# Two products and a sum of the mode mixing moved from VectorE to GpSimd

**Profile.** One profiled execution on the slowest core, in us unless ns is written; L12 is line 12 of the kernel. 1 busy time (PEld: TensorE's weight loads), 2 busy tenths in 40 slices (PEclk: granted clock), 3 DMA queues, 4 the chain that ended last, 5 costly groups with the idle time before them and its releaser, 6 DMA issues.

```text
span 909.9 us, 19376 instructions
## 1 busy us (share of the span) xinstructions
PE 764.6 (84%) x7348; PEld 536.6 (59%) x7348; DVE 539.3 (59%) x1004; ACT 453.1 (50%) x890; POOL 79.8 (9%) x64
## 2 busy tenths in 40 slices
PE   5979999698878865999879899996787796778994
PEld 4748785355654543387767588653565453535883
DVE  5965446665656799526520624557566559954464
ACT  4843526415641777434358434462455238953541
POOL 0000000000100000004630000000011000000066
PEclk9989999889999989999989999997999999889998
DMA  8757000004970000013378900000089200000044
GB/s 239 241 235 292 1 1 3 0 0 77 164 135 0 14 1 1 1 48 138 151 246 292 392 1 2 2 1 0 2 157 170 47 1 3 1 1 1 1 175 196
DMA packets 41583, 78.09 MB, mean 86 GB/s; under 512 B 1424, under 2 KB 34448, under 8 KB 35088
## 3 DMA queue, kind: packets, MB, share of 16 engines
q1 hardware_dynamic: 39184, 60.03, 18.2%
q0 software_dynamic: 2304, 16.78, 10.1%
HBM read 56.61 MB, written 20.19 MB: 84 GB/s over the span
## 4 chain that ended last, share of the span: by engine, by line
PE 53%; issue 24%; DVE 15%; ACT 3%; POOL 3%; DMA 1%; POOLq 0%; DVEq 0%; SPq 0%; ACTq 0%
PE bank_v L682 3%; PE bank_v L511 3%; PE bank_a L479 3%; PE bank_v L762 3%; PE bank_a L534 3%; POOL big L1239 3%; PE bank_v L787 3%; PE bank_v L953 2%; PE bank_a L495 2%; PE bank_a L511 2%; PE bank_v L440 2%; PE bank_v L456 2%; DVE big L1674 2%; DVE bn L1571 2%; PE bank_a L806 2%
## 5 line engine op out<-in xcount | busy, mean ns | idle before, releaser
L1239 POOL TENSOR_TENSOR big<-big 128x512 f32<-128x512 f32 x44 | 63.1, 1460 | 338.1 <-DVE big L1740 338.1
L874 PE MATMUL bank_a<-cst,big 128*128 128x128 f32 x256 | 43.1, 309 | 27.4 <-DVE big L1674 25.9
L1740 DVE TENSOR_TENSOR big<-bank_a,big 128x512 f32<-128x512 f32 x64 | 40.9, 684 | 35.4 <-PE bank_a L985 35.1
L1232 POOL DMA_DIRECT2D big<-x x16 | 16.5, 1029 | 487.3 <-DVE big L1639 487.3
L1151 ACT ACTIVATE big<-bank_a,gs 128x512 f32<-128x512 f32 x64 | 38.8, 688 | 40.7 <-PE bank_a L495 40.7
L1643 DVE COPY h1w<-bank_v 128x512 f32<-128x512 f32 x64 | 43.4, 686 | 22.9 <-PE bank_v L787 22.9
L874 PEld LDWEIGHTS bank_a<-cst,big 128*128 128x128 f32 x256 | 31.8, 157 | 40.0 <-issue 21.0
L1117 ACT ACTIVATE za<-big 128x512 f32<-128x512 f32 x64 | 40.3, 630 | 27.0 <-DVE big L1555 13.0
L1220 ACT ACTIVATE big<-bank_v 128x512 f32<-128x512 f32 x48 | 28.7, 598 | 41.5 <-PE bank_v L953 41.5
L953 PEld LDWEIGHTS bank_v<-wgs,big 128*128 128x128 f32 x384 | 43.8, 192 | 9.1 <-issue 9.1
L953 PE MATMUL bank_v<-wgs,big 128*128 128x128 f32 x384 | 46.1, 278 | 0.0
(11 more groups left out here) (395 smaller groups left out, 1734.7 us busy)
## 6 DMA issues: line engine op xcount, KB each, us to landing
big<-x SPq DMA_DIRECT2D x16, 1024.0 KB, 16.8
big<-x POOLq DMA_DIRECT2D x16, 1024.0 KB, 8.2
out<-big SPq DMA_DIRECT2D x16, 1024.0 KB, 4.1
za<-x SPq DMA_DIRECT2D x16, 512.0 KB, 4.2
zb<-x SPq DMA_DIRECT2D x16, 512.0 KB, 4.3
head_tables<-big SPq DMA_DIRECT2D x1, 3328.0 KB, 29.2
big<-head_tables SPq DMA_DIRECT2D x1, 3328.0 KB, 11.8
col<-cols SPq DMA_DIRECT2D x1, 933.0 KB, 4.8
```

Source lines behind the costliest of these rows:

```text
L874: last = tr(A(n)[:, N * j:N * j + N], big2[:, at:at + N], ident)
L1239: tt(dst, dst, tile_rows(big1, g), ALU.add).then_inc(out_pool.sem, 1)
L1740: tt(tile_rows(big1, k), A(n)[:, :].rearrange("p (e n) -> p e n", e=2), tile_rows(big1, k), ALU.mult)\
```

**Timings so far.**

| | us |
|---|---|
| median of 3 runs | 910.94 (910.82 to 912.15) |
| the profiled execution, its own time | 911.62 |
| its span in the profile | 909.9 |
| TensorE busy (matmul) | 764.6 (84%) |
| VectorE busy | 539.3 (59%) |
| ScalarE busy | 453.1 (50%) |
| GpSimd busy | 79.8 (9%) |

**Reference program.**

```python
def spectral_conv(x, wr, wi, bias, out_hw):
    w = wr + 1j * wi
    xf = jnp.fft.rfft2(x, norm='forward')
    top = jnp.einsum('bixy,ioxy->boxy', xf[:, :, :h, :m2], w[:, :, :h])
    bot = jnp.einsum('bixy,ioxy->boxy', xf[:, :, H - h:, :m2], w[:, :, h:])
    ...
    return jnp.fft.irfft2(of, s=(Ho, Wo), norm='forward') + bias[:, None, None]

# _L0_conv_ref, after the attention
h0 = instance_norm(attn, norm2_w, norm2_b)
h1 = fno_layer(h0, mix_wr[0], mix_wi[0], mix_bias[0], mix_sw[0], mix_sb[0], (H, W), norm=True, act=True)
h2 = fno_layer(h1, mix_wr[1], mix_wi[1], mix_bias[1], mix_sw[1], mix_sb[1], (H, W), norm=True)
out = instance_norm(h2, mon_w, mon_b) + attn
```

**Patch.** GpSimd computes `real[0]` and `real[1]` and adds them, in both layers, once `hc` is complete. VectorE keeps seven instructions: four imaginary products, `real[2]`, `real[3]` and their sum. TensorE takes the sum of `real[2]` and `real[3]` fifth and GpSimd's sum sixth. The product itself becomes a function that both engines call.

```diff
-DVE_STEPS = 59
+DVE_STEPS = 57
...
+        def mixing_product(tt, layer, dst, i, part):
+
+            src = hc.rearrange("p (c g i) -> p c g i", c=CH, i=4)
+            at = COL["mix"].start + 256 * layer + 128 * part
+            w = col[:, at:at + 128].rearrange("p (c i o) -> p c i o", c=CH, i=4)
+            return tt(dst.rearrange("p (c g o) -> p c g o", c=CH, o=4), bc(src[:, :, :, i], 3, 4),
+                      bc(w[:, :, i, :], 2, 32), ALU.mult)
...
-        rows_ready, mixed, osq_ready = sig("rows_ready", 2), sig("mixed", 12), sig("osq_ready", 4)
+        mixed_pool = sig("mixed_pool", 2)
+        rows_ready, mixed, osq_ready = sig("rows_ready", 2), sig("mixed", 10), sig("osq_ready", 4)
...
+        pool_step = sig("pool_step", 4)
...
-                    for k, term in enumerate((imag[0], imag[1], imag[2], imag[3], real[0], real[2])):
-                        pe.wait_ge(mixed.sem, mixed.at(b, 6 * layer + k + 1))
+                    for k, term in enumerate((imag[0], imag[1], imag[2], imag[3], real[2], real[0])):
+                        if k < 5:
+                            pe.wait_ge(mixed.sem, mixed.at(b, 5 * layer + k + 1))
+                        else:
+                            pe.wait_ge(mixed_pool.sem, mixed_pool.at(b, layer + 1))
                         for u in range(2):
                             last = mm(V(n + u)[:, :], K("swap") if k < 4 else ident, term[:, 512 * u:512 * u + 512],
                                       start=k == 0, stop=k == 5)
...
             with pool.Fori(0, BATCH) as b:
+                def mix(layer):
+
+                    pool.wait_ge(vec_done.sem, vec_done.emptied(b, VU("hc" if layer else "rows", 1)))
+                    for i in range(2):
+                        ins = mixing_product(tt, layer, real[i], i, 0).then_inc(pool_step.sem, 1)
+                    pool.wait_ge(pool_step.sem, pool_step.at(b, 2 * layer + 2))
+                    tt(real[0], real[0], real[1], ALU.add).then_inc(mixed_pool.sem, 1)
+
+                mix(0)
                 for j in range(8):
                     pool.wait_ge(y_scaled.sem, y_scaled.at(b, 4 * (j + 1)))
                     pool.dma_start(big1[:, 2048 * j:2048 * j + 2048], x[b, :, 16 * j:16 * j + 16].rearrange("t h w -> t (h w)"),
                                         accum_op=ALU.add).then_inc(x_added.sem, 16)
+
+                mix(1)
...
                     for i in range(4):
-                        product(imag[i], i, 1).then_inc(mixed.sem, 1)
+                        mixing_product(tt, layer, imag[i], i, 1).then_inc(mixed.sem, 1)
                         if beside and i == 0:
                             beside()
-                    for i in (0, 2):
-                        product(real[i], i, 0)
-                        link(product(real[i + 1], i + 1, 0))
-                        tt(real[i], real[i], real[i + 1], ALU.add).then_inc(mixed.sem, 1)
+                    mixing_product(tt, layer, real[2], 2, 0)
+                    link(mixing_product(tt, layer, real[3], 3, 0))
+                    tt(real[2], real[2], real[3], ALU.add).then_inc(mixed.sem, 1)
```

**Effect.** Run time went up by 2.6%.

The kernel became slower: 934.07 us median (931.89 to 940.67, six runs) against 911.09 us (909.52 to 912.15) for the kernel before, a ratio of 1.0257 with a 95% interval of 1.023 to 1.0285, about 23 us. The profiled execution took 933.22 us with a span of 931.5 us, 21.6 us above the 909.9 us of before, at a mean granted clock of 0.939 (before 0.944).

A forecast was written before the change was run, and what follows sets the result against it. TensorE was taken to bound the four mixings; turn-taking adds 3.9 us to each first and 4.3 us to each second mixing, 16.4 us in all (927 us), discounted to 13 us: 924 us, range 911 to 937 us.

The forecast's parts named there:

- TensorE bounds the mixing, so VectorE's three instructions were worth almost nothing: Four mixings: TensorE's matmuls hold the chain; taking 14.6 us off VectorE gains at best 1.6 us in all.
- The engines take turns by whole instructions: Mixings: VectorE and GpSimd instructions with two SBUF inputs run alternately, so both engines' times add up.
- VectorE's and GpSimd's work one after the other, 16.2 us: Each mixing: VectorE's seven instructions (8.5 us) and GpSimd's three (7.7 us) need 16.2 us together.
- the estimated 2.6 us: Mixings: one GpSimd instruction of 128x1024, estimated from 1.28 us for 128x512; 7.7 us for its three.
- What TensorE had left behind them, 2.2 us for one term: End of each mixing: TensorE's last term, a sixth of its 13.22 us, follows both engines' work.
- 18.4 us was forecast for a mixing: First product to mixing's end: 18.4 us, against 14.5 us before in the first mixing and 14.1 us in the second.
- The second layer like the first: Second mixing: also 18.4 us, against 14.1 us before, so 4.3 us more; the first mixing 3.9 us more.
- The discount from 16.4 to 13 us: Four mixings: 16.4 us summed loss taken as 13 us, since some GpSimd time will not hold VectorE up.
- The clock elsewhere: Forecast named only late early products starving TensorE and keeping its clock low, which could make the loss more; no size given.

**Why the forecast of a slower kernel held, and which of its terms were off.**

**The main cause.** While GpSimd ran instructions that read two operands from SBUF, VectorE's instructions with two SBUF operands did not run beside them: the engines took turns, one whole instruction each. A VectorE product of 128x1024 fp32 takes 1.22 us and a GpSimd one 2.4 us where they do not hold each other up; beside each other they took 3.4 us each, wait included. In the first layer VectorE's seven instructions and GpSimd's three together took 14.7 us (196.04 less 181.33), where VectorE's ten had needed 11.7 us (192.55 less 180.86), and TensorE still had two terms, 3.70 us, to do behind them. In the second layer VectorE's first product and a 128x1 addition each waited for a GpSimd product, so TensorE began its terms 5.6 us after VectorE's first product and not 1.7 us. The four mixings each became 4.0 to 4.7 us longer: 17.2 us of the 21.6 us between the profiled executions. With GpSimd's three instructions left out the kernel took 911.63 us beside 913.02 us for the one before; with them kept and the second operand of VectorE's products read from PSUM, 914.85 us.

**TensorE bounds the mixing, so VectorE's three instructions were worth almost nothing: right.** The forecast allowed 1.6 us at best. Without GpSimd's work the four mixings took 55.8 us, before 56.5 us, so 0.75 us was there to win.

**The engines take turns by whole instructions: right.** It was read from a single VectorE addition of 128x512 that took 1.18 us beside GpSimd work and 0.68 us at the least elsewhere, and from the spread of both engines' durations. The Trainium skill says the same in "SBUF — State Buffer", section "Who interferes with whom": a VectorE instruction with two SBUF inputs contends with a GpSimd instruction that reads SBUF, and whoever issues first holds the shared ports for its whole instruction while the other is blocked. The trace agrees: VectorE's second product, issued at 182.47 us, ended at 185.89 us, 1.08 us after GpSimd's first; with GpSimd's instructions cut in halves VectorE's lengths went from 3.4 to 2.3 us. In the traces of these mixings the two alternate strictly while both have work queued, and neither starves the other.

**VectorE's and GpSimd's work one after the other, 16.2 us: too long.** It measured 14.71 us in the first layer. Back to back, VectorE's products start 1.13 us apart (192.44 and 193.57), not 1.22 us, and each of GpSimd's three turns cost VectorE 2.2 us, not the estimated 2.6 us.

**What TensorE had left behind them, 2.2 us for one term: too short, and for a wrong reason.** The forecast let one term follow both engines' work, as if GpSimd's sum were the last to be ready. With strict alternation GpSimd is through its three turns after VectorE's third instruction, at 191.43 us, and VectorE's sum comes last, at 196.04 us. As TensorE takes VectorE's sum before GpSimd's, it had two terms left, 3.70 us. With the two exchanged the first layer's mixings were 1.7 us shorter. The two errors cancelled, which was luck: 18.4 us was forecast for a mixing, 18.51 and 18.35 us were measured.

**The second layer like the first: not so.** The forecast gave both the same working. In the second layer a 128x1 addition with two SBUF operands stands ahead of TensorE's first term. It took 2.08 us in place of 0.16 us, and VectorE's first product 3.22 us in place of 1.23 us, so TensorE's first term came 5.6 us behind VectorE's first product in place of 1.7 us. These 3.9 us are nearly the whole loss of 4.2 us: behind them TensorE waited for VectorE's sum for 0.1 us in the first batch and 0.4 us in the second. That the same forecast fitted both layers is luck as well.

**The discount from 16.4 to 13 us, since some of GpSimd's time would not hold VectorE up: wrong.** Next to nothing of GpSimd's work was hidden: of the 2.4 us of each instruction VectorE lost 2.2 us, and the four mixings lost 17.2 us.

**The clock elsewhere: not in the sum.** The other 4.4 us came in stretches where no instruction had changed. Of these, 1.75 us lie at the start of the second batch and 2.1 us behind the last mixing; in the stretches shown here, which lie in these parts, the granted clock was lower. First before, then after the change; the first pair is the same work, the second the 35 us that begin 124 us behind the last mixing, in which TensorE got through 340 matmul records before and 326 after:

```profile
464.76:514.20 49.44, 47.18 (x351) 32.80 (x351) 6.71 (x27) 36.67 (x58) 0.00 (x0) 0.97 0.86 304
...
860.00:895.00 35.00, 34.36 (x340) 28.89 (x344) 20.59 (x31) 14.27 (x25) 22.88 (x16) 1.00 0.37 151
```

```profile
473.57:524.76 51.19, 48.77 (x351) 33.13 (x350) 6.70 (x27) 36.84 (x58) 0.00 (x0) 0.93 0.86 306
...
879.50:914.50 35.00, 34.61 (x326) 29.26 (x327) 20.57 (x31) 13.22 (x23) 21.91 (x16) 0.95 0.37 151
```

Where VectorE alone made delays of the same kind, with GpSimd's three instructions left out, 5.9 us were lost outside the mixings, so this part does not need GpSimd. Why the clock falls in just these stretches is not settled. The times spread with the clock: the six executions after the change ranged over 8.8 us, with the longest (940.67 us) at the lowest mean clock (0.925); 19 executions of the kernel before ranged over 6.5 us. The forecast of 924 us was 10 us short: 3.4 us from the discount, 0.8 us in the mixings beyond the 16.4 us, 4.4 us outside them, and the rest between the profiled executions and the medians. The range of 911 to 937 us held the median of 934.07 us.

**What to carry to other kernels.**

Work moved from VectorE to GpSimd ran beside it here only where VectorE's instructions did without a second SBUF operand; GpSimd instructions with one SBUF operand were not tried. Before moving a `tensor_tensor`, look in the trace for a VectorE instruction with two SBUF inputs that overlaps a GpSimd one and see whether its length grows, and add the two engines' times instead of taking the larger. First ask who is waited for: here TensorE was the one, and with GpSimd's work free the four mixings together gained 0.75 us. If such an overlap can't be avoided, let the consumer take GpSimd's result as soon as it is ready (1.7 us for each first-layer mixing), and look for small two-operand instructions that gate another engine; keeping such a one out of the overlap should help, but was not tried.

**What the runs showed of the hardware.**

- A small instruction waits about as long as a large one: an addition of 128x1 went from 0.16 to 2.08 us behind one GpSimd product of 128x1024, and TensorE's first term waited for it. Products of 128x1024 waited 2.2 us.
- The operand's place decides, not the buffer: with VectorE's second input in PSUM both engines read the same `hc` side by side in 1.21 and 2.40 us.
- TensorE kept the high clock level over a wait of 1.55 us (eight matmuls in 3.70 us). With GpSimd's instructions cut in halves, TensorE had its early terms sooner and then waited 3.57 us; after that it ran the eight in 6.48 us, mean granted clock 0.57, next to 1.00. After a still longer wait, 4.65 us in the second batch, they took 5.38 us, so the length of the wait alone does not set the loss. The two first-layer mixings, in which this happened, took 4.1 us more than with whole instructions; the kernel (943.8 us) lost a further 8.3 us outside the mixings.
